# Blind prediction: a reordered prologue, and batches normalised one per half step, in an attention, cross-attention and mixture layer

## What was changed

The input transfers, the loads of the later stages' weights, and the work of the prologue on all engines are put in another order. GpSimd clears `QC`, `KC` and `Vg` ahead of the inverse root of the variance, clears `QC` as f32 words, takes the roots in two halves, splits the first weights once `xn` and `wd_l` are done, and makes the low part of the context. The down projection starts on each half of the tokens by itself. The first four content blocks come right behind it, then the key rope projection, then the whole projection of group 0 with eight content blocks between its parts, then context and value blocks in turn with the last four content blocks. The key rope is done in two halves of four batches, the first in the prologue and the second in step 0. Step 0 no longer projects. Four loads of 1 MB go out after steps 3 to 6. In the loop one batch is normalised per half step, its reciprocal and its product in different places. Some tiles move to other addresses, as they share memory with others at other times.

```diff
             sp.dma_start(wd_raw[:], wdkr).then_inc(s_wd, 16)
-            sp.dma_start(posi[:], pos).then_inc(s_pos, 16)
+            sp.dma_start(up[:], wup).then_inc(s_up, 16)
+            sp.dma_start(Wraw[:, 0], wqr[0]).then_inc(s_w[0], 16)
             sp.dma_start(kvw_raw[:], xwkv).then_inc(s_kw, 16)
             for k in range(KT):
                 sp.dma_start(ctx_raw[:, k], ctxT[:, k]).then_inc(s_ctx[k], 16)
-            sp.dma_start(up[:], wup).then_inc(s_up, 16)
-            for g in range(2):
-                sp.dma_start(Wraw[:, g], wqr[g]).then_inc(s_w[g], 16)
-            sp.dma_start(wo_sb[:], wo).then_inc(s_wo, 16)
-            sp.dma_start(wx_raw[:], xwq).then_inc(s_wx, 16)
-            for t, d in ((xwo_sb, xwo), (bw_raw, bw), (ag_raw, ag)):
-                sp.dma_start(t[:], d).then_inc(s_ffn, 16)
+            sp.dma_start(Wraw[:, 1], wqr[1]).then_inc(s_w[1], 16)
+            sp.dma_start(posi[:], pos).then_inc(s_pos, 16)
+            sp.dma_start(ag_raw[:], ag).then_inc(s_ffn, 16)
...
             store(0)
-            store(1)
             sp.wait_ge(s_yx[0], 16 * 6)
             sp.wait_ge(s_zero, 3)
             contents(0, 0)
             sp.wait_ge(s_ws, 1)
             sp.dma_start(Wraw[:, 0], wqr[2]).then_inc(s_w[0], 16)
+            contents(1, 1)
+            store(1)
             store(2)
+            sp.wait_ge(s_kc, 2)
+            spelled(step, 0, 1)
             store(3)
-            sp.wait_ge(s_kc, 2)
-            spelled(step, 0, 0)
-            sp.wait_ge(s_yx[1], 16 * 6 * (KT - 1))
-            spelled(step, 1, 2)
+            spelled(step, 2, 2)
+            sp.wait_ge(s_yx[3], 16 * 6)
+            sp.wait_ge(s_uv, B)
+            sp.wait_ge(s_kvr, 2)
+            for g, (t, d, done) in enumerate(((wo_sb, wo, s_wo), (wx_raw, xwq, s_wx), (xwo_sb, xwo, s_ffn), (bw_raw, bw, s_ffn))):
+                spelled(step, 3 + g, 3 + g)
+                sp.dma_start(t[:], d).then_inc(done, 16)
+            for T in range(1, KT):
+                sp.wait_ge(s_yx[T], 16 * 6)
...
-            pool.wait_ge(n_var[0], 1)
-            nc.gpsimd.tensor_tensor(rstd[:, 0], rstd[:, 0], power[:].to_broadcast([P, B]), ALU.pow).then_inc(n_sd[0], 1)
-
-
-
-            pool.wait_ge(n_sd[0], 1)
-            nc.gpsimd.memset(QC[RD:P], 0.0).then_inc(s_zero, 1)
+            pool.wait_ge(s_con, 2)
+            nc.gpsimd.memset(QC[RD:P].bitcast(F32), 0.0).then_inc(s_zero, 1)
             pool.wait_ge(s_zero, 1)
             nc.gpsimd.memset(KC[96:P], MS).then_inc(s_zero, 1)
             pool.wait_ge(s_zero, 2)
             nc.gpsimd.memset(Vg[:], 0.0).then_inc(s_zero, 1)
             pool.wait_ge(s_zero, 3)
+            for i in range(2):
+                part = rstd[:, 0, i * B // 2:(i + 1) * B // 2]
+                pool.wait_ge(n_var[0], i + 1)
+                nc.gpsimd.tensor_tensor(part, part, power[:].to_broadcast([P, B // 2]), ALU.pow).then_inc(n_sd[0], 1)
...
+            pool.wait_ge(n_xn[0], B)
+            pool.wait_ge(s_wds, 1)
             split(0, 0)
-            split(1, 1)
+            for k in range(KT):
+                pool.wait_ge(s_kvh, k + 2)
+                nc.gpsimd.tensor_tensor(CTl[:, k], ctx_raw[:, k], CTh[:, k], ALU.subtract).then_inc(s_ctl, 1)
             pool.wait_ge(s_ce, 6)
             for i in range(2):
                 nc.gpsimd.tensor_copy(KC[0:RD, i, :], KS[0:RD, :]).then_inc(s_kc, 1)
-            pool.wait_ge(s_kv, B)
+            split(1, 1)
+            pool.wait_ge(s_kvl, 1)
...
+            for b in range(4):
+                x_high(b)
+            act.wait_ge(s_up, 16)
+            nc.scalar.activation(up_h[:], up[:], ACT.Copy, scale=WS).then_inc(s_wdh, 1)
+            for b in range(4, B):
+                x_high(b)
+            act.wait_ge(s_kw, 16)
+            nc.scalar.activation(kvw_h[:], kvw_raw[:], ACT.Copy, scale=WS).then_inc(s_kvh, 1)
+            latent_high(0)
+            latent_high(1)
+            ctx_high(0)
+            latent_high(2)
+            latent_high(3)
+            for i in range(4):
+                up_high(i)
+            for k in range(1, KT):
+                ctx_high(k)
+            latent_high(4)
+            latent_high(5)
+            act.wait_ge(s_zero, 1)
+            for c in range(4):
+                q_high(0, 0, c)
+                up_high(4 + 2 * c)
+                up_high(5 + 2 * c)
...
+            x_stats(0)
+            x_stats(1)
             for b in range(B):
-                dve.wait_ge(s_x[b], 16)
-                last = nc.vector.bn_stats(stats[:, b, :], xs[:, b, :])
-            link(last)
-            for b in range(B):
-                last = nc.vector.bn_aggr(mv[:, 0, b, :], stats[:, b, :])
-            link(last)
-            nc.vector.tensor_scalar(rstd[:, 0], mv[:, 0, :, 1], EPS, None, ALU.add).then_inc(n_var[0], 1)
-            dve.wait_ge(n_sd[0], 1)
-            for b in range(B):
+                dve.wait_ge(n_sd[0], b // 4 + 1)
                 nc.vector.tensor_scalar(xn[:, b, :], xs[:, b, :], mv[:, 0, b, 0:1], rstd[:, 0, b:b + 1],
                                         ALU.subtract, ALU.mult).then_inc(n_xn[0], 1)
...
+            dve.wait_ge(s_wdh, 2)
+            nc.vector.scalar_tensor_tensor(up_l[:], up[:], WS, up_h[:], ALU.mult, ALU.subtract).then_inc(s_wds, 1)
+            for n in range(4):
+                latent_low(n)
+            for i in range(4):
+                up_low(i)
+            latent_low(4)
+            latent_low(5)
             dve.wait_ge(s_kvh, 1)
             nc.vector.scalar_tensor_tensor(kvw_l[:], kvw_raw[:], WS, kvw_h[:], ALU.mult, ALU.subtract).then_inc(s_kvl, 1)
-            for k in range(KT):
-                dve.wait_ge(s_kvh, k + 2)
-                nc.vector.tensor_tensor(CTl[:, k], ctx_raw[:, k], CTh[:, k], ALU.subtract).then_inc(s_kvl, 1)
-
-            dve.wait_ge(s_wdh, 2)
-            nc.vector.scalar_tensor_tensor(up_l[:], up[:], WS, up_h[:], ALU.mult, ALU.subtract).then_inc(s_wds, 1)
-
+            for c in range(4):
+                q_low(0, 0, c)
+                up_low(4 + 2 * c)
+                up_low(5 + 2 * c)
...
+            def k_rope(half):
+                b0 = half * B // 2
+                nb = slice(b0, b0 + B // 2)
+                dve.wait_ge(s_kvo, 4 * (half + 1))
+                if half:
+                    dve.wait_ge(s_kvr, 1)
...
+            k_rope(0)
+            for i in range(12, 16):
+                up_low(i)
...
             def step(g, par):
-                if reached(g, 1, 1):
+                if reached(g, 2, 1):
                     q_low(g - 1, 1 - par, 3)
-                    for b in range(4, B):
+                for b in range(4, B):
+                    if reached(g, 1, 1):
                         row_max(g - 1, 1 - par, b)
-                if reached(g, 0):
+                    if b == 5:
+                        inverse_sums(g, 0)
+                if reached(g, 1):
                     q_low(g, par, 0)
+                apply_sums(g, 0)
                 if reached(g, 1, 1):
                     max_out(g - 1, 1)
-                piece(g, 0)
+                if reached(g, 1):
+                    q_low(g, par, 1)
+                for b in range(4):
+                    if reached(g, 0):
+                        row_max(g, par, b)
+                    if b == 1:
+                        inverse_sums(g, 1)
+                if reached(g, 1):
+                    q_low(g, par, 2)
+                apply_sums(g, 1)
                 if reached(g, 0):
-                    q_low(g, par, 1)
-                    for b in range(4):
-                        row_max(g, par, b)
-                    q_low(g, par, 2)
                     max_out(g, 0)
-                piece(g, 1)
-                piece(g, 2)
-
-            def piece(g, n):
-
-                if isinstance(g, int) and g >= 13 and (g - 13) % 8 < 3 and (g - 13) // 8 < KT - 1:
-                    m = 3 * ((g - 13) % 8) + n
-                    if m < B:
-                        normalise((g - 13) // 8, m)
+                if isinstance(g, int) and g == 0:
+                    k_rope(1)
+
+            def share(g, t):
+
+                if isinstance(g, int) and 13 <= g < 8 * (KT - 2) + 17 and (g - 13) % 8 < 4:
+                    return (g - 13) // 8, 2 * ((g - 13) % 8) + t
+
+            def inverse_sums(g, t):
+                if share(g, t):
+                    T, b = share(g, t)
+                    sl = slice(b * S, (b + 1) * S)
+                    dve.wait_ge(s_ud[T], 32 * GH)
+                    chain[0] += 1
+                    nc.vector.reciprocal(SU[:, T, sl], SU[:, T, sl]).then_inc(s_dch, 1)
+
+            def apply_sums(g, t):
+                if share(g, t):
+                    T, b = share(g, t)
+                    sl = slice(b * S, (b + 1) * S)
+                    dve.wait_ge(s_dch, chain[0])
+                    nc.vector.tensor_tensor(U[:, T, sl], U[:, T, sl], SU[:, T, sl], ALU.mult).then_inc(s_un, 1)
...
             pe.wait_ge(s_wds, 1)
```

(202 more changed lines are left out.)

84 lines of the change are left out of this document (48 added, 36 removed).

## What the kernel has to compute

```python
# x [8,128,512]; ctx [8,128,512]; positions [8,128]
x = x + attn(layernorm(x))        # 128 heads, HEAD_DIM 4, LATENT 64, ROPE 64
x = x + xattn(layernorm(x), ctx)  # 32 query heads, 8 key/value heads, rope
x = x + ffn(layernorm(x))         # base matrix, 8 low-rank experts, top 2

def attn(x):
    c_q, c_kv = x @ Wq_down, x @ Wkv_down
    q_c, k_c, v_c = heads(c_q @ Wq_up), heads(c_kv @ Wk_up), heads(c_kv @ Wv_up)
    q_r, k_r = heads(x @ Wq_rope), x @ Wk_rope      # k_r is shared by all heads
    scores = (q_c . k_c + q_r . k_r) / sqrt(68)
    return softmax(scores) @ v_c @ Wo
```

## Baseline

| | value |
|---|---|
| time, median of 3 runs | 944.68 us (943.26 to 948.06) |
| profiled execution, its own time | 944.35 us |
| span of the profile | 942.6 us, granted clock 0.983 |
| busy: TensorE matmul | 853.6 us (91%) |
| busy: VectorE | 634.8 us (67%) |
| busy: ScalarE | 521.2 us (55%) |
| busy: GpSimd | 287.8 us (31%) |
| DMA | 74.65 MB, mean 79 GB/s |

### One profiled run, no edit

One profiled execution on the slowest core, in us unless ns is written; L12 is line 12 of the kernel. 1 busy time (PEld: TensorE's weight loads), 2 busy tenths in 40 slices (PEclk: granted clock), 3 DMA queues, 4 the chain that ended last, 5 costly groups with the idle time before them and its releaser, 6 DMA issues. The chain is left out here.

```text
span 942.6 us, 17079 instructions
## 1 busy us (share of the span) xinstructions
PE 853.6 (91%) x5464; PEld 417.3 (44%) x5464; DVE 634.8 (67%) x1178; ACT 521.2 (55%) x1061; POOL 287.8 (31%) x231
## 2 busy tenths in 40 slices
PE   1499999999999989999999999999867798999986
PEld 0254444444444434444444444444323455666652
DVE  7988656666666677666677656677537567888764
ACT  1375555656555546555545565645340677777761
POOL 5412224323422432234222432340042323333210
PEclk9999999999999999999999999999997998999999
DMA  9326332333334323433332244332120000000000
GB/s 353 132 86 229 94 98 72 88 90 89 93 94 114 83 76 81 105 95 98 86 98 73 73 101 109 96 84 59 38 64 18 1 1 2 13 13 13 13 12 34
DMA packets 50717, 74.65 MB, mean 79 GB/s; under 512 B 9456, under 2 KB 33008, under 8 KB 50160
## 3 DMA queue, kind: packets, MB, share of 16 engines
q1 hardware_dynamic: 50672, 74.11, 28.1%
HBM read 38.16 MB, written 18.87 MB: 61 GB/s over the span
## 5 line engine op out<-in xcount | busy, mean ns | idle before, releaser
L769 DVE TENSOR_REDUCE mneg<-PS 128x4 f32<-128x512 f32 x256 | 170.9, 690 | 108.8 <-PE PS L1070 106.9
L559 ACT ACTIVATE PR<-PS 128x512 f32<-128x512 f32 x256 | 152.5, 597 | 102.2 <-PE PS L1090 98.0
L1055 PE MATMUL PS<-XTh,Wh 128*128 128x512 f16 x512 | 194.6, 380 | 1.8 <-issue 1.1
L1055 PE MATMUL PS<-XTh,Wl 128*128 128x512 f16 x512 | 194.2, 379 | 0.0
L1055 PE MATMUL PS<-XTl,Wh 128*128 128x512 f16 x512 | 193.8, 379 | 0.0
L764 DVE SCALAR_TENSOR_TENSOR QS<-PS,QC 64x512 f16<-64x512 f32 x256 | 175.4, 685 | 13.4 <-ACT QC L552 6.3
L420 POOL TENSOR_TENSOR Wh<-Wraw,wscale 128x1024 f16<-128x1024 f32 x32 | 60.8, 1901 | 371.4 <-PE PS L1055 371.3
L552 ACT ACTIVATE QC<-PS 64x512 f16<-64x512 f32 x256 | 150.9, 590 | 15.1 <-PE PS L1055 4.8
L565 ACT ACTIVATE OS<-PS 128x512 f32<-128x512 f32 x64 | 38.2, 597 | 165.4 <-PE PS L1100 165.4
L1070 PEld LDWEIGHTS PS<-KC,QC 112*128 112x128 f16 x1024 | 73.5, 97 | 87.5 <-issue 30.1
L1070 PE MATMUL PS<-KC,QC 112*128 112x128 f16 x1024 | 100.0, 220 | 9.8 <-DVE mneg L769 9.8
(11 more groups left out here) (203 smaller groups left out, 1110.3 us busy)
## 6 DMA issues: line engine op xcount, KB each, us to landing
Wraw<-in_wqr SPq DMA_DIRECT2D x32, 512.0 KB, 4.7
QS<-QC SPq DMA_DIRECT2D x64, 256.0 KB, 3.0
head_outputs<-OS SPq DMA_DIRECT2D x256, 40.0 KB
q_content_parts<-stg SPq DMA_DIRECT2D x12, 256.0 KB, 3.4
k_content_parts<-stg SPq DMA_DIRECT2D x12, 256.0 KB, 3.6
QC<-q_content_parts SPq DMA_DIRECT2D x128, 24.0 KB
KC<-k_content_parts SPq DMA_DIRECT2D x32, 96.0 KB
xs<-in_x SPq DMA_DIRECT2D x8, 256.0 KB, 4.3
```

Of the source, the lines that this page charges most:

```text
L559: nc.scalar.activation(PR[:, b, :], PS[:, bB[b % 2], :], ACT.Exp, scale=ATT_SCALE).then_inc(s_e, 1)
L769: nc.vector.tensor_reduce(mneg[:, par, b // 4, :, b % 4], PS[:, bA[b % 2], :].rearrange("p (j k) -> p j k", j=GH), AX.X, ALU.max, negate=T ...
L1055: last = mm(PS[:, bQ[c % 2], :], wt[:, par, k, p * P:(p + 1) * P], xt[:, k, sl], start=(k == 0 and n == 0), stop=(k == KT - 1 and n == 2))
```

## On the chip

Run time went down by 3.5%.

The changed kernel takes 912.89 us (median of 4 runs, 910.07 to 913.79) against 945.12 us before (4 runs): ratio 0.9651, 95% interval 0.9618 to 0.9684, so 32 us less.

A forecast was written before the change was run, and what follows sets the result against it. The prediction took TensorE to bound the kernel, leaving gains only where it idles, in the prologue and at a few loop waits. It summed 944.7 - 17 (prologue, net) - 6 (loop) = 922 us, range 913 to 932.

The forecast's parts named there:

- VectorE is held up by GpSimd, and the change frees it: Prologue: eight `xn` take 20.38 us beside GpSimd's `QC` memset and weight splits; moving those makes `xn` 4.4 us.
- The rival, that the input transfers hold `xn` up: Prologue: input transfers, not GpSimd, slow `xn`, so its 20.38 us stay; part of the slower ending, chance of slower 0.03.
- 22 us won at the down projection, about 5 given back, 17 net: Prologue: second half of the down projection ends near 25 us, not 47; less later waits, net about 17 us.
- the wait for the first latents: Prologue: a wait for the first latents gives back about 2 us of the 22 us won.
- the one at the end of the context and value blocks: Prologue: a wait at the end of the context and value blocks gives back 1.5 us.
- the pace of the row maxima and the second key rope in step 0: Step 0, without its projection, runs at the row maxima's pace, plus the second key rope: about 2 us given back.
- The loop is worth 6 us: Loop: normalising one batch per half step, reciprocal and product apart, removes about 6 of 9.8 us waiting for row maxima.
- Slower after all, because four 1 MB loads in steps 3 to 6 delay the small transfers: Steps 3 to 6: loads delay each step's small transfers by 3 us, `xn` stays slow, giving 956 us; chance of slower 0.03.

## Afterwards

### Why the prediction was right in direction and too small

**Main cause.** The kernel became 32 us faster (945.12 to 912.89 us) for two reasons. In the prologue, GpSimd's memsets and weight splits no longer stand beside VectorE's f32 work on SBUF tiles: 17.3 us net in the traces. In the loop, VectorE no longer normalises two batches in one piece: 13.06 us, about half of it because GpSimd's splits ran beside these pairs too. The kernel before with just these two things, and its old order of matmuls and transfers, takes 912.42 us beside 913.63 us for the changed kernel; its trace has 15.3 of the prologue's 17.3 us, and the other 2.0 come with the new order of the matmuls and the transfers.

**VectorE is held up by GpSimd, and the change frees it: right.** The prediction said that eight `xn` instructions (normalised rows) would go from 20.38 to about 4.4 us because GpSimd's memsets and weight splits no longer run beside them. They take 3.73 us. With only the three memsets put back beside them in the changed kernel, they take 8.86 us and the kernel 917.04 us; with only GpSimd's order changed in the kernel before, they take 3.74 us. The trace of before shows the same in detail: the first `xn` reached TensorE at 20.05 us, just behind the 6.92 us memset that ended at 19.62, and until the last `xn` ended at 33.05 us GpSimd ran eight instructions, one for each `xn`. The rival, that the input transfers hold `xn` up, is out, since the transfers were the same in the run with the memsets late.

The Trainium skill, "SBUF — State Buffer", section "Who interferes with whom", says that VectorE and GpSimd share one pair of ports as an exclusive lock held for a whole instruction, and that a VectorE instruction wants it when it runs in a mode with two ports, or when it has two inputs in SBUF and GpSimd's instruction reads SBUF. The traces agree: `wd_l` (two SBUF inputs) took 2.87 us beside a split and 0.95 us without, while `XTl` (one input in PSUM) took 3.27 us for five instructions in the kernel before, behind the last split, and 3.28 us beside splits after. One row doesn't fit: the inverse root of four elements, 1.32 us long in the profile, ran beside `xn` in the changed kernel, and the eight `xn` took 3.73 us as against 3.74 us with nothing beside them.

**22 us won at the down projection, about 5 given back, 17 net: right in sum.** The down projection ended at about 47 us before (it began at 41.74 and has 24 matmuls at 0.216 us) and hands over at 25.5 us after, 21.4 us earlier. The first row maxima of group 0 are passed on (instruction `mT`) 19.85 us earlier, the second ones 17.42 us, and from group 4 on it is 17.33 us. So 4.1 us were given back where 5.5 had been forecast: the wait for the first latents is 0.5 us and not 2, the one at the end of the context and value blocks 1.5 us as foreseen, with 0.9 us more inside them, and step 0 gives back 2.4 us. Up to the first `mT` these waits and those for row maxima are 4.5 us, where the kernel before had 1.9 us of its own.

**Why step 0 gives 2.4 us back: half right.** The prediction named the pace of the row maxima and the second key rope in step 0. No wait of TensorE names the second rope. It does wait for row maxima (1.6 us in all), but ahead of the first `mT` of group 0, as it does for the last low part of the content (1.5 us). What wasn't foreseen is what follows. TensorE was busy 1.93 us between 62 and 67 us, its granted clock fell in that stretch and stood at 0.50, the 1.2 GHz level, until 71.7 us. In the windows of the changed kernel (stretch, length, busy us and number of instructions of TensorE's matmuls and weight loads, VectorE, ScalarE and GpSimd, granted clock, DMA share and GB/s):

```profile
62.00:67.00 5.00, 1.93 (x19) 1.24 (x19) 3.27 (x5) 0.81 (x2) 4.46 (x4) 0.81 0.00 0
67.00:72.00 5.00, 5.00 (x19) 2.33 (x18) 4.23 (x7) 0.00 (x0) 2.44 (x2) 0.50 0.25 53
72.00:77.00 5.00, 4.50 (x26) 1.92 (x24) 3.16 (x5) 3.55 (x6) 0.00 (x0) 1.00 0.00 0
```

Between 66.97 and 71.66 us the starts in TensorE's timeline are 0.43 us apart instead of 0.216, eleven times: 11 x 0.21 = 2.3 us, about the 2.43 us by which the gain shrinks from the first `mT` to the second (19.85 to 17.42). The half step between them took 11.25 us here, 11.32 and 11.02 us in the two other traces with the changed prologue, and 8.23 to 8.82 us in the five with the old order of the matmuls.

**The loop is worth 6 us: this is the step that failed.** The prediction took about 6 us out of the row of waits for row maxima (9.8 us, six times), because only some of them would fall where batches are normalised. All six do: two per gathered quarter, 1.8, 1.9, 1.8, 1.9, 1.8 and 0.6 us, each behind two batches in one piece at the end of a step. And the price is more than the wait: a half step with such a pair takes 11.24 us and not 9.18, 2.06 us for a wait of 1.8. In one of the six the granted clock fell as well (0.53 from 485 to 488 us), and that half step took 12.90 us where the same one took 11.23 in a run with the same loop. The sum over all half steps is 13.06 us. With the new placing alone the kernel before takes 931.46 us beside 946.99, and with two batches per step that never follow each other, in the old places, its loop is 11.95 us shorter.

The prediction didn't look for GpSimd in this step, and it is there too. Beside five of the six pairs GpSimd splits the next weights, and the two products on `U` take 0.81 to 0.90 and 1.07 us; beside the sixth, in step 30, it doesn't, the products take 0.29 us each, and the half step is longer by 0.75 us (9.86 against 9.11) and not by 2.1. Without the fall of the clock, the five half steps are longer by 2.09 us on average. An estimate from these rows divides the 13 us into 5 x (2.09 - 0.75) = 6.7 us for the splits, 6 x 0.75 = 4.5 us for the length of the pairs, and 1.7 us for the clock. In the changed kernel no product in the loop stands beside a split: each takes 0.28 us. With the right size for this term, 945 - 17 - 13 = 915 us would have been forecast, 2 us from the measured time.

**Slower after all, because four 1 MB loads in steps 3 to 6 delay the small transfers: did not happen.** The loads went out between 123 and 179 us, in groups 3 to 6, and landed in 5.0 to 5.5 us. From the second `mT` of group 2 to that of group 4 the gain even widens by 0.70 us (16.63 to 17.33), from there to group 12 it stands at 17.33 us to within 0.02 us, and with the waits for `QC<-mT` at 0.4 us in the loop no transfer is late. The 956 us of that forecast is 944.7 plus four times 3, with the 6 us of the loop left out of it.

**What stays open.** How much the loop would gain with GpSimd's splits moved and the pairs left as they are wasn't run; the 6.7 us is an estimate. The 1 us between two batches per step in the old places and the new placing, with reciprocal and product apart and the product off the splits, is read from traces only; the medians of these two kernels differ by 5 us, and of the 5 us between their traces 2.4 us stand there by the second `mT` of group 0. What the new order of the matmuls and the transfers are worth each, of 2 us together, is open as well. What sets whether TensorE's clock falls behind one wait and not behind a like one wasn't tried.

### What to carry to other kernels

When an elementwise instruction on SBUF tiles takes several times what its shape takes elsewhere in the same trace, look at what GpSimd runs at that moment before looking at transfers, and move GpSimd's work to where VectorE reads PSUM; then look where it lands, because with only GpSimd's order changed in the kernel before, half of a 19 us gain went to the next VectorE work that it met. A wait in a tight pipeline is priced by how much longer the step gets, not by the idle time in the table of waits, and the number of waits is to be held against the number of places that could cause them. Side work of an engine with little slack goes in pieces no longer than that slack: here one batch of 1.7 us cost 0.1 us, two in a row cost 0.75 us where nothing ran beside them (2.4 us) and 2.1 us where GpSimd's splits did (3.7 us).

### What the runs showed of the hardware

- VectorE and GpSimd slow each other down: where `CTl` on VectorE met the splits, `CTl` took 2.91 us each instead of 1.16, and GpSimd's instructions 2.75 to 2.99 us instead of 1.89 to 2.13.
- A short VectorE instruction can take as long as GpSimd's: a scaling of 128x64 elements that takes 0.19 us alone took 1.9 to 2.1 us beside a split. The product on `U` in the loop took 0.81 to 1.08 us beside one and 0.28 us alone.
- A memset of the same bytes, beside `xn` both times, took 3.81 us as 4096 f32 elements and 6.92 us as 8192 f16 elements per partition; the f32 one took 3.51 us where VectorE ran only the batch statistics beside it.
- Short waits cost more than themselves where the granted clock falls behind them: at step 0 of the changed kernel, waits of at most 1.51 us each were followed by 4.7 us of matmuls at 0.50 (2.3 us lost), and in one loop step of the kernel before a wait of 1.8 us by about 3 us at 0.53 (1.7 us lost), while the other waits of that length were not.
- Not every GpSimd instruction holds VectorE up: the inverse root of four elements (1.32 us) ran beside `xn` without slowing it (3.73 us for eight, 3.74 us without).
